# GpSimd waits for each pair of indirect transfers before issuing the next (one core)

**Profile.** One profiled execution on the slowest core, in us unless ns is written; L12 is line 12 of the kernel. 1 busy time (PEld: TensorE's weight loads), 2 busy tenths in 40 slices (PEclk: granted clock), 3 DMA queues, 4 the chain that ended last, 5 costly groups with the idle time before them and its releaser, 6 DMA issues.

```text
span 518.5 us, 11142 instructions
## 1 busy us (share of the span) xinstructions
PE 426.8 (82%) x2936; PEld 367.5 (71%) x2936; DVE 323.2 (62%) x998; ACT 293.8 (57%) x757; POOL 293.9 (57%) x293
## 2 busy tenths in 40 slices
PE   2569697599999899999999998999697777878530
PEld 2467584488888898898879887987586756757400
DVE  3188969876978958798668786778264031103652
ACT  2253452476578588687678758664555545556300
POOL 1030127705827677867775578667857776525572
PEclk9959969969989999999999999999789999999955
DMA  5793105404635644765585467665756776869632
GB/s 202 173 303 102 38 2 151 129 27 128 184 114 165 186 132 134 218 187 168 158 243 159 131 178 221 165 169 154 218 144 194 215 200 176 243 163 246 170 84 56
DMA packets 111235, 83.33 MB, mean 161 GB/s; under 512 B 10104, under 2 KB 106120, under 8 KB 110920
## 3 DMA queue, kind: packets, MB, share of 16 engines
q1 hardware_dynamic: 102552, 65.24, 45.6%
q0 software_dynamic: 8192, 16.79, 10.9%
q10 hardware_dynamic: 432, 0.58, 0.3%
HBM read 53.41 MB, written 29.17 MB: 159 GB/s over the span
## 4 chain that ended last, share of the span: by engine, by line
PE 43%; POOL 16%; DVE 13%; issue 11%; ACT 8%; DMA 6%; SPq 1%; POOLq 0%; DVEq 0%; ACTq 0%
PE ps_o L621 11%; PE ps_hid L604 11%; POOL x_sort L828 10%; POOL og L838 4%; ACT hid L759 3%; PE bank L563 3%; ACT xn L660 3%; POOL rstd L805 2%; PE bank L519 2%; PE bank L526 2%; PE ps_x L592 2%; DMA xs<-in_x 2%; PE bank L505 2%; DMA out<-y 2%; PE bank L555 2%
## 5 line engine op out<-in xcount | busy, mean ns | idle before, releaser
L828 POOL DMA_INDIRECT x_sort<-xn,slots x128 | 136.5, 1066 | 86.9 <-DVE slots L939 49.9
L838 POOL DMA_INDIRECT og<-o_sort,slots x128 | 124.9, 976 | 67.6 <-issue 56.1
L759 ACT ACTIVATE hid<-ps_hid,wbuf 128x128 f32<-128x128 f32 x368 | 105.1, 370 | 91.8 <-PE ps_o L621 68.5
L604 PE MATMUL ps_hid<-xs_t,wbuf 128*128 128x128 f32 x736 | 105.2, 289 | 11.4 <-ACT xs_t L749 10.9
L604 PEld LDWEIGHTS ps_hid<-xs_t,wbuf 128*128 128x128 f32 x736 | 96.2, 202 | 22.7 <-ACT xs_t L749 17.9
L621 PE MATMUL ps_o<-w_f,hid 128*128 x736 | 102.3, 283 | 8.9 <-issue 5.4
L621 PEld LDWEIGHTS ps_o<-w_f,hid 128*128 128x128 f32 x736 | 91.0, 195 | 17.1 <-issue 16.3
L1035 DVE SCALAR_TENSOR_TENSOR u<-og,gate,bank 128x128 f32<-128x128 f32 x64 | 21.9, 343 | 72.0 <-PE bank L584 60.2
L805 POOL TENSOR_TENSOR rstd<-var_eps,minus_half 128x8 f32<-128x8 f32 x16 | 26.7, 1668 | 60.4 <-DVE var_eps L859 60.3
L994 DVE SCALAR_TENSOR_TENSOR conv<-v_t,lepe_f,conv 128x1024 f32<-128x1024 f32 x32 | 40.2, 1257 | 4.7 <-ACT conv L703 4.2
L749 ACT ACTIVATE xs_t<-ps_x,mod 128x512 f32<-128x512 f32 (+1 forms) x48 | 37.2, 775 | 2.9 <-PE ps_x L592 2.9
(11 more groups left out here) (123 smaller groups left out, 681.5 us busy)
## 6 DMA issues: line engine op xcount, KB each, us to landing
wbuf<-in_w SPq DMA_DIRECT2D x184, 129.0 KB
xg<-x_sort SPq DMA_DIRECT2D x40, 256.0 KB
o_sort<-o_s SPq DMA_DIRECT2D x40, 256.0 KB
xs<-in_x SPq DMA_DIRECT2D x16, 256.0 KB, 4.1
out<-y SPq DMA_DIRECT2D x16, 256.0 KB
x_sort<-u SPq DMA_DIRECT2D x15, 256.0 KB, 6.4
x_sort<-xn,slots POOLq DMA_INDIRECT x128
og<-o_sort,slots POOLq DMA_INDIRECT x128, 3.5
```

What stands on the lines that cost most here:

```text
L604: last = pe.matmul(ps_hid[k % 2][:, m % 2, h, :], wbuf[w % W_RING][:, h * P:(h + 1) * P], xs_t[q % XS_RING][:, t], start=True, stop=True)
L759: last = act.activation(hid[k % HID_RING][:, m % 2, h, :], ps_hid[k % 2][:, m % 2, h, :], ACT.Gelu, bias=w[:, HID + h:HID + h + 1])
L828: pool.indirect_dma_start(x_sort[b % SORTS], bass.IndirectOffsetOnAxis(ap=at, axis=0), xn2[b % XN2][:, n, :], None).then_inc(s_scat[b % SO ...
L838: pool.indirect_dma_start(og[:, k, n, :], None, o_sort[b % 2], bass.IndirectOffsetOnAxis(ap=at, axis=0)).then_inc(s_gat[n], 16)
```

**Starting point.**

- time, median of 3 runs: 517.11 us (515.38 to 521.02)
- the profiled execution's own time, and its span: 520.41 us, 518.5 us
- PE / PEld busy: 426.8 / 367.5 us
- DVE / ACT / POOL busy: 323.2 / 293.8 / 293.9 us
- chain that ended last: PE 43%, POOL 16%, DVE 13%, issue 11%, ACT 8%, DMA 6%
- mean granted TensorE clock: 0.929

**Reference program.**

```python
h = _layernorm(x, axis=-1) * (1 + ca) + sa
x = x + ga * _L0_attn_ref(h, Wq, Wk, Wv, Wg, Wo, lepe_w, lepe_b)      # linear attention, 8 heads of 16
h = _layernorm(x, axis=-1) * (1 + cb) + sb
x = x + gb * _L0_ffn_ref(h, Wg, bg, W1, b1, W2, b2)

# in _L0_ffn_ref: D = 128, hidden H = 256, E = 8 experts, K = 2
probs = softmax((einsum('bsd,de->bse', x, Wg) + bg) / TEMP)
vals, idx = top_k(probs, K)                                          # two experts of each token
gates = mask / (sum(mask) + EPS)
h = gelu(einsum('bsd,edh->besh', x, W1) + b1)
out = einsum('besh,ehd->besd', h, W2) + b2
y = einsum('bse,besd->bsd', gates, out)
```

**Modification.** A wait is added at the end of each `scat` step and of each `gat` step: GpSimd goes on only when the pair of indirect transfers that it has just issued has landed.

```diff
                     for k in range(TOP):
                         at = slots[b][:, k * J + n:k * J + n + 1]
                         pool.indirect_dma_start(x_sort[b % SORTS], bass.IndirectOffsetOnAxis(ap=at, axis=0),
                                                 xn2[b % XN2][:, n, :], None).then_inc(s_scat[b % SORTS], 16)
+
+                    pool.wait_ge(s_scat[b % SORTS], 16 * TOP * (J * (b // SORTS) + n + 1))
                 elif kind == "gat":
...
                         pool.indirect_dma_start(og[:, k, n, :], None, o_sort[b % 2],
                                                 bass.IndirectOffsetOnAxis(ap=at, axis=0)).then_inc(s_gat[n], 16)
+                    pool.wait_ge(s_gat[n], 16 * TOP * (b + 1))
```

**Forecast.** GpSimd was taken to bound the kernel: 76 us to the first scatter + 538 for 128 pairs + 23 for powers + about 20 of slot waits + 8 at the end gives 665 us, range 610 to 720.

**Outcome.** New time over old: 1.378, so slower.

The changed kernel takes 713.74 us (median of 10 runs, 708.11 to 715.57) against 517.09 us for the kernel before (median of 10): 1.378 times as long, with a 95% interval of 1.373 to 1.383, or 196.7 us more. The profiled execution's span is 711.7 us.

The account below looks back on a forecast made before the run.

Parts of the forecast that it names:

- GpSimd would take over from TensorE: GpSimd sets the end: 16 pairs and two powers take 71 us per batch element, against about 55 of TensorE.
- second in line: Before the change, GpSimd was placed behind TensorE (busy 426.8 of 518.5 us), its 256 indirect transfers taking 261 us.
- 76 us to the first scatter: Start of the kernel: the first scatter starts at 76.39 us, and all 128 pairs follow it.
- 128 pairs: Scatters and gathers on GpSimd: 128 pairs at 4.2 us each, 538 us.
- 12 powers: GpSimd's powers still to be done among the pairs: 12 at 1.9 us, 23 us.
- waits for slots: GpSimd's waits right behind its own powers: about 20 us, which stay after the change.
- the end: Combining and storing after the last pair: 8 us.
- 4.2 us for a pair with its wait: Each pair on GpSimd, first issue to landing: 3.7 to 4.8 us, taken as 4.2.
- That a scatter lands as a gather does: Scatters on GpSimd were assumed to land as gathers do, 2.4 to 4.2 us from issue, median 3.5.
- The way to no change: Waits fall into GpSimd's 225 us of idle time: end stays at about 517 us; chance of within 1%: 0.02.
- little idle time after the middle of the kernel: Argument, with the last pair's 3.7 us, against the waits falling into GpSimd's idle time.
- Load on the queues: Most pairs share queues with weights and tiles, the last flew past nearly empty ones: 4.2 us instead of 3.7.

**Why the prediction was right, and which term was too small.**

**The main cause.** GpSimd works through a fixed order, and after the change it stops 128 times until a pair of transfers has landed: 262.7 us of waits for landings, of which about 226 us are new. From a pair's first issue to what GpSimd does next, its timeline shows 4.49 us in the mean, where an undisturbed pair had taken about 2.5. The kernel got 196.7 us longer (713.74 us against 517.09 us). With each wait set to the pair before the one just issued, so that GpSimd issues while a pair flies, the kernel took 528.79 us; with 1.7 us of other GpSimd work in the place of each wait and no landing waited for, it took 685.04 us, and GpSimd's own work made 62% of the chain that ended last, DMA 3%. So it is not the wait instruction that costs the time, nor a queue that has run dry, but the time for which each pair keeps GpSimd from its next step.

**That GpSimd would take over from TensorE: right.** Before, TensorE led the chain with 43% of the span; after, it has 10%, while DMA, GpSimd and the gaps called issue have 80%. (GpSimd had been called second in line before the change; that holds for the chain, with 16%, but VectorE was busy for longer, 323.2 us against 293.9.) TensorE is held up where the layer norm's power sits in GpSimd's queue behind the pairs. The longest such case in the trace of the changed kernel (start, duration, engine, idle time before and what ended it):

```profile
489.96 0.96 POOL L840 DMA_INDIRECT og<-o_sort,slots  x1 [0.30 <-issue]
492.53 1.67 POOL L805 TENSOR_TENSOR rstd<-var_eps,minus_half 128x8 f32<-128x8 f32 x1 [1.61 <-DMA og<-o_sort,slots]
494.29 0.20 POOL L807 TENSOR_TENSOR shift<-minus_mean,rstd 128x8 f32<-128x8 f32 x1
494.58 3.18 ACT L660 ACTIVATE xn<-x,shift,rstd 128x128 f32<-128x128 f32 x8 [26.67 <-POOL shift L807]
...
496.28 1.12 PE L555 MATMUL bank<-consts_f,xn 128*128 128x128 f32 x4 [27.52 <-ACT xn L660]
```

The power of 1.67 us starts at 492.53, when the gather pair before it has landed. VectorE had written its input (`var_eps`) at 463.0, so it stood for 29 us behind pairs; ScalarE had waited 26.7 us for it, and TensorE 27.5 us.

**The sum: 76 us to the first scatter, 128 pairs, 12 powers, waits for slots, and the end.** The measured terms are 75.6, 575 (128 x 4.49), 23, 26.5 (17.95 and 8.52) and 8 us, together 708 of the span's 711.7; the rest are small waits and gaps. All of the forecast terms held but two. The prediction gave 665 us, and its range of 610 to 720 held the result.

**The term that was too small: 4.2 us for a pair with its wait.** It measured 4.49 us, which is 37 us over 128 pairs. What the sum left out is the step behind the landing: from there to GpSimd's next indirect issue the chain of waits shows 0.26 to 0.27 us (0.07 us where a power follows), which makes up to 35 us over 128 pairs. The prediction had ended the pair where VectorE starts on the gathered rows, 0.03 us after the landing in the last pair of the changed kernel, and took that for the moment at which GpSimd goes on. What is left of 4.49 us without this step is 4.22 us from the first issue to the landing, so the 4.2 came out. That is in part luck: 4.2 was a choice between 3.7 and 4.8 us, and the 4.8 rested on a median of 3.5 us from a transfer's own issue, where the changed kernel has medians of 2.5 and 2.6 us.

**The waits for slots: 20 us foreseen, 26.5 measured.** They stay, as was said: the two come right behind GpSimd's own powers. With the waits for the gathers taken out again, so that only the scatters wait, they grew to 50.8 us after the first scatter, and that kernel took 631.16 us where 595 had been expected.

**That a scatter lands as a gather does** had no row behind it. It held: medians of 2.5 and 2.6 us from the issue, and 4.51 and 4.48 us for a pair in the mean. With waits for scatters alone the kernel took 631.16 us, for gathers alone 606.46 us.

**The way to no change, that the waits fall into idle time: it fell.** GpSimd had been idle for some 225 us before, but only a small part of the new waits could go there: 66 us of it lay ahead of the first scatter, and 91 us in the gaps called issue, most of them the 0.3 us between two transfers. Of about 226 us of new waits the span took 193. The reason given against this way, that there was little idle time after the middle of the kernel, was a misreading: from 260 us on GpSimd was busy for 163.6 of 258.5 us.

**Load on the queues** was named as the reason for going above 3.7 us. A quiet pair of scatters takes 3.75 us, the last two pairs of gathers are 3.99 us apart, and the mean is 4.49. With 20 MB less of weight loads the changed kernel took 689.32 us, 24 us less, and the kernel before with the same loads 516.68 us, nearly unchanged. So a part of the excess is shown to be load; the greater part isn't explained.

**What to carry to other kernels.**

A wait for a landing on the engine that issues the transfer costs the whole flight and the restart behind it, each time: count issue gap, flight and restart (here 1.26 + 2.23 + 0.27 us for a pair of scatters in a quiet stretch) times the number of stops, against the issue time alone (2.5 us a pair). If such a wait must be there, put it one pair later: here that saved 185 of the 197 us. And read an issuing engine by how fast it gets through its order of work, not by its busy share, which fell from 57% to 41% as it became what sets the time.

**What the runs showed of the hardware.**

- From a landing to the next indirect issue on GpSimd 0.26 to 0.27 us passed, in quiet and in loaded stretches alike; to a power that followed it was 0.07 us.
- The 64 KB indirect transfers landed 2.2 us after their issue at best and 5.6 us at most, scatter and gather nearly the same in the median (2.5 and 2.6 us). In DMA: Bandwidth & Descriptors, section "Latency and other measured facts", the Trainium skill puts the fixed part of a transfer down to the memory's access latency, smaller under a lighter load. The direction agrees: with 20 MB less of weight loads the mean pair went from 4.5 to 4.3 us. The runs do not tell a smaller fixed part from less queueing.
- Cutting all but the first ten weight loads from 129 KB to 16 KB took their queue's bytes from 65.24 to 45.11 MB but its share of the 16 engines only from 33% to 25%, in a span 24 us shorter and at the same number of packets.
